# Expanding the state-space input on TensorE in 32-row, 64-column pieces instead of 64-row, 128-column pieces

### What is the reference?

```python
proj = seq @ W_proj.T + b_proj
x_in  = proj[..., :192];  delta = softplus(proj[..., 192:384] + dt_bias)
Bm, Cm = proj[..., 384:400], proj[..., 400:416]      # 16 states
...
h_t = exp(delta_t[..., None] * A) * h_{t-1} + (delta_t * x_t)[..., None] * Bm_t[:, None, :]
y_t = einsum('bdn,bn->bd', h_t, Cm_t)                # 192 channels, 16 states
out = (y + x_in * D) @ W_out.T + b_out
```

### Which lines change?

The diagonal of B spans 32 positions instead of 64. A window is filled with 32 matmuls that contract over 32 rows and yield 64 columns, instead of 16 that contract over 64 rows and yield 128. `b_diag` has half the elements, and so has each of the four VectorE instructions that write it. The order of positions changes with it: operations of ScalarE and GpSimd that wrote or read in order now do it in runs of 32, two copies of ScalarE for `b_rows` and two products of GpSimd for `dx` become one each over the same elements, and `dx_t` gets a second buffer. The DMA transfers, the scans, the decays, `sum_states` and the projections have the same shapes. Lines of the diff that only write out a helper are left out here.

```diff
-        dx_t = sb("dx_t", [128, 3, 4, 128])
+        dx_t = sb("dx_t", [128, 2, 3, 4, 128])
...
-        b_diag = sb("b_diag", [128, 4, 8, 2, 128])
+        b_diag = sb("b_diag", [128, 4, 8, 2, 64])
...
-        lane = sb("lane", [128, 128])
+        lane = sb("lane", [128, 64])
...
-            return t.rearrange("p (a g z) -> p g a z", a=4, g=2)[:, g]
...
-        def by_lane(t, w):
-            return t[:, 256 * w:256 * w + 256].rearrange("p (k r j) -> p r k j", k=2, r=2)
-        def in_order(t, w):
-            return t[:, 256 * w:256 * w + 256].rearrange("p (r k j) -> p r k j", k=2, r=2)
+            return t.rearrange("p (a g k j) -> p g a k j", a=4, g=2, k=4, j=32)[:, g]
+        def by_lane(t):
+            return t.rearrange("p (k a j) -> p a k j", k=4, a=4, j=32)
+        def in_order(t):
+            return t.rearrange("p (a k j) -> p a k j", a=4, k=4, j=32)
...
-                    for k in range(2):
-                        for g in range(2):
-                            at = 128 * (2 * g + k)
-                            for r in range(2):
-                                rows = slice(64 * r, 64 * r + 64)
-                                for par in range(2):
-                                    made = nc.tensor.matmul(u_ps[64 * par:64 * par + 64, w % U_RING, r, at:at + 128],
-                                                            dx_t[rows, db, 2 * win + k, 64 * g:64 * g + 64],
-                                                            b_diag[rows, npq, 4 * win + 2 * k + g, par, :], start=True, stop=True)
-                                    if k == 1 and g == 1:
-                                        made.then_inc(u_filled, 1)
+                    for c in range(8):
+                        k, g = divmod(c, 2)
+                        for r in (2 * win, 2 * win + 1):
+                            rows = slice(32 * r, 32 * r + 32)
+                            for par in range(2):
+                                at = 256 * g + 64 * k
+                                made = nc.tensor.matmul(u_ps[64 * par:64 * par + 64, w % U_RING, r - 2 * win, at:at + 64],
+                                                        dx_t[rows, n.s, db, k, 64 * g:64 * g + 64],
+                                                        b_diag[rows, npq, c, par, :], start=True, stop=True)
+                                if c == 7:
+                                    made.then_inc(u_filled, 1)
...
-                            last = nc.scalar.activation(by_run(xn[0:C, ci, g, :]), of_half(x[:, ci, :], g), ACT.Identity,
+                            last = nc.scalar.activation(by_lane(xn[0:C, ci, g, :]), of_half(x[:, ci, :], g), ACT.Identity,
...
-                    nc.scalar.activation(by_lane(b_rows[:, :], 0), in_order(scratch[0:64, :], 0), ACT.Copy)
-                    nc.scalar.activation(by_lane(b_rows[:, :], 1), in_order(scratch[0:64, :], 1), ACT.Copy).then_inc(bc_kept, 1)
-                    nc.scalar.activation(c_rows[64:128, :], scratch[64:128, :],
+                    nc.scalar.activation(b_rows[:, :], scratch[0:64, :], ACT.Copy).then_inc(bc_kept, 1)
+                    nc.scalar.activation(in_order(c_rows[64:128, :]), by_lane(scratch[64:128, :]),
...
-                    b = b[:, :, None, :].to_broadcast([128, 16, 64, 2])
-                    m = lane[:, :].rearrange("p (j i) -> p j i", i=2)[:, None, :, :].to_broadcast([128, 16, 64, 2])
+                    b = b[:, :, None, :].to_broadcast([128, 16, 32, 2])
+                    m = lane[:, :].rearrange("p (j i) -> p j i", i=2)[:, None, :, :].to_broadcast([128, 16, 32, 2])
...
-                    for w in range(2):
-                        made = nc.gpsimd.tensor_tensor(by_lane(dx[:, :], w), in_order(x_kept[:, :], w), in_order(delta[:, db, :], w), ALU.mult)
-                    made.then_inc(dx_made, 1)
+                    nc.gpsimd.tensor_tensor(view(dx[:, :]), view(x_kept[:, :]), d, ALU.mult).then_inc(dx_made, 1)
```

More of the change, by code:

```diff
@@ L652, in of_half @@
         def of_half(t, g):
-            return t.rearrange("p (a g z) -> p g a z", a=4, g=2)[:, g]
-        def by_run(t):
-            return t.rearrange("p (a z) -> p a z", a=4)
-        def by_lane(t, w):
-            return t[:, 256 * w:256 * w + 256].rearrange("p (k r j) -> p r k j", k=2, r=2)
-        def in_order(t, w):
-            return t[:, 256 * w:256 * w + 256].rearrange("p (r k j) -> p r k j", k=2, r=2)
+            return t.rearrange("p (a g k j) -> p g a k j", a=4, g=2, k=4, j=32)[:, g]
[3 more added lines that the diff above has]
+            return t.rearrange("p (a k j) -> p a k j", a=4, k=4, j=32)
         def res_rows(t, g):
@@ L681, in load_residual @@
                         for q in range(3):
-                            sp.dma_start(by_run(x_res[64 * g:64 * g + 64, q, :]),
+                            sp.dma_start(x_res[64 * g:64 * g + 64, q, :].rearrange("p (a z) -> p a z", a=4),
                                          res_rows(image(sources, n), g)[:, q]).then_inc(res_loaded, 16)
@@ L689, in store @@
                             sp.dma_start(res_rows(image(targets, n), g)[:, q],
-                                         by_run(x_res[64 * g:64 * g + 64, q, :])).then_inc(out_stored, 16)
+                                         x_res[64 * g:64 * g + 64, q, :].rearrange("p (a z) -> p a z", a=4)).then_inc(out_stored, 16)
                 def store_c(n):
@@ L694, in store_c @@
                     for g in range(2):
-                        sp.dma_start(of_half(c_dram[n.s], g),
-                                     by_run(c_rows[64 + 32 * g:80 + 32 * g, :])).then_inc(c_stored, 16)
+                        sp.dma_start(c_dram[n.s].rearrange("n (a g z) -> g n a z", a=4, g=2)[g],
+                                     c_rows[64 + 32 * g:80 + 32 * g, :].rearrange("p (a z) -> p a z", a=4)).then_inc(c_stored, 16)
                 def load_c(n, q):
@@ L713, in load_delta @@
                         for par in range(2):
-                            sp.dma_start(of_half(delta_rep[64 * par:64 * par + 64, db, :], g),
-                                         by_run(delta[64 * g:64 * g + 64, db, :])).then_inc(rep_loaded[db], 16)
+                            sp.dma_start(delta_rep[64 * par:64 * par + 64, db, :].rearrange("p (a g z) -> p g a z", a=4, g=2)[:, g],
+                                         delta[64 * g:64 * g + 64, db, :].rearrange("p (a z) -> p a z", a=4)).then_inc(rep_loaded[db], 16)
                 def prologue(n):
@@ L805, in sum_states @@
                             last = nc.tensor.matmul(y_ps[64 * g:64 * g + 64, :], state_sum[:, :],
-                                                    of_half(h[:, s % S_RING, npi, :], g),
+                                                    h[:, s % S_RING, npi, :].rearrange("p (a g z) -> p g a z", a=4, g=2)[:, g],
                                                     start=(npq == 0 and npi == 0), stop=(npq == 3 and npi == 1))
@@ L964, in take_delta @@
                     await_fill(act, f)
-                    nc.scalar.activation(delta[:, db, :], scratch[:, :], ACT.Abs)
+                    nc.scalar.activation(in_order(delta[:, db, :]), by_lane(scratch[:, :]), ACT.Abs)
                     if not (n.first and db == 0):
                         act.wait_ge(delta_made, n.count(3, db))
-                    nc.scalar.activation(relu[:, :], scratch[:, :], ACT.Relu).then_inc(drained, 1)
+                    nc.scalar.activation(in_order(relu[:, :]), by_lane(scratch[:, :]), ACT.Relu).then_inc(drained, 1)
                     await_drained(act, f)
@@ L990, in take_x @@
                     await_fill(act, f)
-                    nc.scalar.activation(y_sb[:, n.s, db, :], scratch[:, :], ACT.Copy,
+                    nc.scalar.activation(in_order(y_sb[:, n.s, db, :]), by_lane(scratch[:, :]), ACT.Copy,
                                          scale=d_skip[n.layer][:, db:db + 1])
@@ L999, in take_dx @@
                     await_fill(act, f)
-                    nc.scalar.activation(dx_t[:, db, :, :].rearrange("p k m -> p (k m)"), scratch[:, :],
+                    nc.scalar.activation(dx_t[:, n.s, db, :, :].rearrange("p k m -> p (k m)"), scratch[:, :],
                                          ACT.Copy).then_inc(drained, 1)
@@ L1187, in make_dx @@
                     await_drained(pool, fill(n, f"x.{db}"))
+                    view = lambda t: t.rearrange("p (k a j) -> p k a j", k=4, a=4, j=32)
+                    d = delta[:, db, :].rearrange("p (a k j) -> p k a j", a=4, k=4, j=32)
                     if db:
@@ L1980, in shape_constants @@
     out["state_sum"] = (p[:, None] % 64 == np.arange(64)[None, :]).astype(np.float32)
-    out["lane"] = np.repeat(p[:, None] % 64 == np.arange(64)[None, :], 2, 1).astype(np.float32)
+    out["lane"] = np.repeat(p[:, None] % 32 == np.arange(32)[None, :], 2, 1).astype(np.float32)
     out["ones"] = np.ones((1, 2, 2, 512), np.float32)
```

### Where does the old version spend its time?

One profiled execution on the slowest core, in us unless ns is written; L12 is line 12 of the kernel. 1 busy time (PEld: TensorE's weight loads), 2 busy tenths in 40 slices (PEclk: granted clock), 3 DMA queues, 4 the chain that ended last, 5 costly groups with the idle time before them and its releaser, 6 DMA issues.

```text
span 4398.1 us, 116298 instructions
## 1 busy us (share of the span) xinstructions
PE 3819.0 (87%) x47408; PEld 2270.2 (52%) x47408; DVE 3408.0 (77%) x3492; ACT 2112.6 (48%) x2803; POOL 2663.9 (61%) x973
## 2 busy tenths in 40 slices
PE   4994898998989984789989899899899898998997
PEld 4994666666666652344444444444444444444443
DVE  6555576666665762698998998989989989989896
ACT  2331444434434442555555555555555555555553
POOL 1121211211112110599999999999999999999997
PEclk9997999999999997799999999999999999999999
DMA  9624232422423321353543544544535435445443
GB/s 102 85 39 105 73 112 68 119 81 80 120 68 101 99 61 49 88 117 77 122 105 86 121 97 98 115 91 108 119 76 121 106 83 120 101 96 117 91 96 70
DMA packets 370565, 416.16 MB, mean 95 GB/s; under 512 B 31273, under 2 KB 283949, under 8 KB 370017
## 3 DMA queue, kind: packets, MB, share of 16 engines
q1 hardware_dynamic: 370050, 408.68, 41.1%
HBM read 267.09 MB, written 91.16 MB: 81 GB/s over the span
## 4 chain that ended last, share of the span: by engine, by line
PE 38%; DVE 11%; issue 8%; ACT 1%; SPq 1%; POOL 0%; DVEq 0%; DMA 0%; POOLq 0%; ACTq 0%
PE ssm_u_ps L792 13%; PE ssm_y_ps L805 12%; DVE ssm_h L1093 7%; PE ssm_scratch L856 6%; PE ssm_scratch L822 4%; DVE ssm_b_diag L1117 3%; PE ssm_scratch L832 1%; DVE ssm_stats L1100 1%; PE ssm_scratch L847 1%; SPq L726 1%; ACT ssm_o_sb L1008 1%; DVE ssm_y_sb L1122 0%; ACT ssm_x_kept L995 0%; PE ssm_scratch L841 0%; POOL ssm_h L1173 0%
## 5 line engine op out<-in xcount | busy, mean ns | idle before, releaser
L1173 POOL TENSOR_TENSOR ssm_h<-ssm_h,ssm_c_rep 128x2048 f32<-128x2048 f32 x384 | 1745.0, 4549 | 150.7 <-DVE ssm_h L1093 144.6
L930 ACT ACTIVATE ssm_decay<-ssm_delta_rep,ssm_a_neg 128x1024 f32<-128x1024 f32 x768 | 862.5, 1144 | 599.1 <-DVE ssm_h L1093 596.2
L1093 DVE TENSOR_TENSOR_SCAN ssm_h<-ssm_decay,ssm_h,ssm_u_ps 128x512 f32<-128x512 f32 x768 | 943.6, 1255 | 199.7 <-PE ssm_u_ps L792 199.7
L792 PE MATMUL ssm_u_ps<-ssm_b_diag,ssm_dx_t 64*64 64x128 f32 x24576 | 855.3, 280 | 208.5 <-DVE ssm_h L1093 133.6
L792 PEld LDWEIGHTS ssm_u_ps<-ssm_b_diag,ssm_dx_t 64*64 64x64 f32 x24576 | 685.1, 136 | 659.5 <-issue 657.0
L1093 DVE TENSOR_TENSOR_SCAN ssm_h<-ssm_decay,ssm_u_ps 128x512 f32<-128x512 f32 x768 | 887.0, 1194 | 44.4 <-PE ssm_u_ps L792 21.4
L805 PE MATMUL ssm_y_ps<-ssm_h,ssm_state_sum 128*64 128x512 f32 x3072 | 786.0, 635 | 5.6 <-POOL ssm_h L1173 5.6
L1707 ACT ACTIVATE l_probs<-l_work 128x532 f32<-128x532 f32 (+1 forms) x384 | 217.7, 567 | 559.6 <-PE l_work L1561 552.9
L1117 DVE TENSOR_TENSOR ssm_b_diag<-ssm_b_t,ssm_lane 128x2048 f32<-128x2048 f32 x128 | 432.8, 3383 | 27.5 <-ACT ssm_b_t L985 27.5
L1959 POOL TENSOR_TENSOR l_rstd<-l_var_eps,l_minus_half 96x2 f32<-96x2 f32 x16 | 11.1, 694 | 585.9 <-DVE l_var_eps L1796 585.9
L1876 DVE RECIPROCAL l_den<-l_den 96x1024 f32<-96x1024 f32 x32 | 209.6, 6549 | 196.3 <-ACT l_den L1720 196.3
(11 more groups left out here) (163 smaller groups left out, 5618.8 us busy)
## 6 DMA issues: line engine op xcount, KB each, us to landing
ssm_c_rep<-ssm_c_by_state SPq DMA_DIRECT2D x256, 512.0 KB, 6.4
ssm_delta_rep<-ssm_delta SPq DMA_DIRECT2D x384, 128.0 KB, 4.3
l_qk_parts<-l_qk SPq DMA_DIRECT2D x48, 768.0 KB, 4.8
ssm_x<-x_after_l SPq DMA_DIRECT2D x32, 768.0 KB, 6.1
ssm_x_res<-x_after_l SPq DMA_DIRECT2D x192, 128.0 KB, 4.3
l_x<-x SPq DMA_DIRECT2D x64, 192.0 KB, 8.8
x_after_l<-l_x SPq DMA_DIRECT2D x64, 192.0 KB, 4.1
l_x<-x_after_l SPq DMA_DIRECT2D x16, 768.0 KB, 5.5
```

The lines of the kernel that those rows point to most:

```text
L792: made = nc.tensor.matmul(u_ps[64 * par:64 * par + 64, w % U_RING, r, at:at + 128], dx_t[rows, db, 2 * win + k, 64 * g:64 * g + 64], b_dia ...
L930: nc.scalar.activation(decay[:, 2 * (s % 2) + npi, :], delta_rep[:, db, :], ACT.Exp, scale=a_neg[:, n.layer, col:col + 1]).then_inc(decay_ ...
L1093: nc.vector.tensor_tensor_scan(h[:, s % S_RING, npi, t], decay[:, 2 * (s % 2) + npi, t], u, start, ALU.mult, ALU.add).then_inc(scanned, 1)
L1173: nc.gpsimd.tensor_tensor(view, view, c_rep[:, 2 * q:2 * q + 2, :], ALU.mult).then_inc(c_applied, 1)
```

### How fast was the old version?

| | before |
|---|---|
| time, median of 3 (lowest to highest) | 4401.59 us (4399.89 to 4405.49) |
| the profiled execution: time, span | 4399.89 us, 4398.1 us |
| busy in the span: TensorE matmul / weight load | 3819.0 us (87%) / 2270.2 us (52%) |
| busy: VectorE / ScalarE / GpSimd | 3408.0 us (77%) / 2112.6 us (48%) / 2663.9 us (61%) |
| mean granted TensorE clock | 0.953 of full speed |

### Did it help?

The edit cost 0.81% of the run time.

| | before | after |
|---|---|---|
| time, median (lowest to highest) | 4400.8 us (4399.11 to 4405.49), 6 runs | 4433.27 us (4422.32 to 4450.03), 6 runs |
| ratio, with 95% interval | | 1.0081 (1.0062 to 1.0099) |
| span of the profiled execution | 4398.1 us | 4428.7 us |

What follows compares the result with a forecast made beforehand. The prediction took TensorE, GpSimd and VectorE to be close to the limit in the scan layers, leading in turns, TensorE for most of an image. 4402 - 134 + 261 = 4529 us; it expected 4525 us, between 4290 and 4860.

Steps and rivals of the forecast that it cites:

- The relief of VectorE: Scan layers, diagonals: 216 us of VectorE given back, worth only TensorE's 133.6 us wait ahead of the fills, so 134 us off.
- The cost of a burst of fills: TensorE's fill windows: twice the matmuls and loads add 0.34 us in each of 768 windows, 261 us in all.
- the prediction's rival: Fills: small tiles run side by side at their columns' pace, 1.11 us a window, giving 4268 us; chance of faster 0.31.
- The reordered copies and products: Copies and products in runs of 32 move the same elements and count as nothing.

### Why the time rose by 32 us, and what of the prediction was right or wrong

**The main cause.** The change makes TensorE the engine that sets the pace of the scan layers and doubles the instructions of its largest piece of work, and while the long transfers of C and delta fill the DMA engines those instructions come too late. With these transfers cut to an eighth, the changed kernel took 4312 us instead of 4433, while the same cut left the kernel before at 4399 us. That is 121 us for late instructions. In a stretch that was looked at closely, TensorE stands in the middle of a burst for 0.7 to 2.6 us, once for every packet of 256 instructions; each gap ends 2.4 to 2.8 us after such a packet starts, and after the longest of them it ran at the granted clock 0.50 for some 3 us more. What delays the packets beside the transfers is not shown. The steps:

| step | read from | us |
|---|---|---|
| kernel before | | 4401 |
| half diagonals alone | 4265 measured | -136 |
| twice the instructions, transfers short | 4312 against 4265 | +47 |
| the long transfers beside them | 4433 against 4312 | +121 |
| changed kernel | | 4433 |

Each step is the difference of two measured times, so that the sum closes by itself; what it shows is the size of each. The second step compares two kernels that differ in their transfers and in the order of positions too; the cut of the transfers moved the kernel before by less than 0.2%. It was not tried on the kernel with half diagonals.

**The relief of VectorE: right in size, in its parts only partly.** The prediction took off only the 134 us that TensorE waited for the scans, and not the 216 us that half of the diagonals seemed to be. Halving the diagonals alone saved 136 us. But of the wait for the scans only 100 us went (133.6 to 33.5); the gaps at the turns of the loop gave 28 us and TensorE's busy time 21 us, and 16 us went into a longer wait for a copy of ScalarE. That these parts come to about 134 again is luck. The 216 were wrong in themselves (432.8 us of diagonals became 280.6, since one took 2194 ns and not half of 3383), but the sum did not hang on them.

**The cost of a burst of fills: wrong, and this is the step that failed.** The prediction read 1.91 us for two windows, 30 ns for a matmul with its load, as a pace set at least partly by loads or issue, and put 0.34 us on each window, 261 us in all. A whole burst went from 1.03 to 1.09 us, 0.06 us, and 768 of them are 46 us. The changed kernel with short transfers took 47 us more than the kernel with half diagonals; that the two figures agree is in part an accident, since between these runs the busy time of the fills rose by 57 us (849.9 to 907.1) and that of all of TensorE's matmuls by 79 us (2316.50 to 2395.26), while its waits fell by some 35 us. By any of these figures the term of 261 us was several times too large. With the same columns, twice the loads and matmuls made a burst 6% longer: their number does not set its pace, and 128 instructions fit in 1.09 us. That the columns set it, as the prediction's rival had it, fits this, but no run changed them. Two things could have told. The weight side was busy for 0.89 us of a window's 1.11, but with a mean of 136 ns for one load and 32 loads in a window several ran at once, so this busy time bounded nothing. And 0.9 us of a window doubling or not doubling are two outcomes; a third of the way between is neither. By the Trainium skill, page "TensorEngine Tiling (Array Packing)", section "Key Properties", different tiles can load weights and multiply in parallel. The trace agrees, with 64 loads of 139 ns mean in a burst of 1.09 us.

**Late instructions: missing.** The prediction counted instructions as work of TensorE and never as bytes to be fetched. The profile before had signs: a queue of instructions with 397 packets of 16 KB, a DMA share of 1.0 in stretches (1.02 and 1.03 in the slices at 2933 and 2934 us), and 3.9 us of "issue" at most turns of the loop, though those gaps proved to be no sign of the transfers, which could be cut without shortening them. With the transfers short the changed kernel was 88 us faster than the one before, so the rival outcome of the prediction, 4268 us if the columns set the pace, erred in leaving out the 47 us and the supply. The forecast, 4525 us from a sum of 4529, was 124 us above the kernel before; it had the right sign by luck, because a term taken far too large (261 for about 47) stood in for one that was missing (121).

**The reordered copies and products: right.** The prediction put them at nothing. TensorE's waits for `x_kept` and `dx` ahead of the transposes are 11.3 us before and 11.3 us after.

The page "Runtime: NRT & Kernel Launch" of the Trainium skill, section "Instruction fetch mechanics", has it that each engine fetches its instructions by a DMA queue of its own in blocks of 16 KiB, 256 instructions, and that the cost of crossing from one block to the next is mostly hidden. The trace agrees on the block (9.65 MB in 589 packets, 64 bytes for an instruction). On the cost it agrees where the transfers are short, with almost no gap inside a burst; beside long ones it does not, and the measured 121 us decide.

**Why doubling alone does not add up.** Cutting the columns in two without any relief for VectorE cost 84 us, and the relief alone gave 136, which would make 4349 us together, and the changed kernel takes 4433. In the run with the cut alone TensorE still waited 107 us for the scans, so that a late instruction often only took the place of such a wait. Once the scans let go, every gap would count. That reading follows from the waits of the two kernels (107.4 us against 13.5 us); it was not isolated by a run of its own.

### What carries over to other kernels?

Count instructions as traffic: when a change cuts matmuls into smaller ones, work out how soon a packet of 256 instructions is used up and see whether long transfers fill the DMA engines in that stretch. Here 5.3 us for a packet cost 121 us beside such transfers, and the kernel before, with 80 instructions in 2.90 us and so about 9.3 us for a packet (an estimate), lost nothing. If the two meet, look for a way to shorten or spread the transfers before judging the tile size; here they were only cut short by leaving rows out, and spreading them was not tried. Where tiles of TensorE run side by side, don't take the pace of a burst from the busy time of the weight side: twice the loads cost 0.06 us in 1.03. And price a relief by the waits that it can end (134 us), not by the work that it removes, and look in the run at which waits it did end.

### What did the hardware show that was not expected?

- 32-row by 64-column fills and 64-row by 64-column fills take the same 1.09 us for 64 recorded matmuls with as many loads, 8.5 ns for an instruction; 32 matmuls of 128 columns with as many loads take 1.03 us.
- An eighth of the replicating transfers left the kernel before at 4399 us: transfers that fill the DMA engines cost it nothing, with 64 fill instructions to a window. With 128 they cost 121 us.
- The diagonals hold GpSimd up. The lines are of the kernel before, of the kernel before with half of each diagonal left unwritten, and of after, the same sum of 512 elements in the scan layers:

```profile
L1183 POOL TENSOR_TENSOR ssm_delta<-ssm_relu,ssm_delta 128x512 f32<-128x512 f32 x93 | 245.5, 2640 | 0.0
```
```profile
L1184 POOL TENSOR_TENSOR ssm_delta<-ssm_relu,ssm_delta 128x512 f32<-128x512 f32 x93 | 170.3, 1832 | 7.9 <-ACT ssm_delta L972 7.9
```
```profile
L1179 POOL TENSOR_TENSOR ssm_delta<-ssm_relu,ssm_delta 128x512 f32<-128x512 f32 x93 | 153.3, 1649 | 26.2 <-ACT ssm_delta L969 25.7
```

It fell from 2640 to 1832 ns when only the diagonals were halved, and to 1649 ns in the changed kernel, though it was not edited in either. How the two engines hinder each other was not looked into, and the gain lies off TensorE's path.
